# A three-layer graph network with a mixture-of-experts stage: the gather loop packs edges across target tiles

## The chip, the core and the metric

The kernel is one program on one core of a Trainium2 chip. The metric is the device time of one execution in microseconds. Before the change it is 4478.61 us, the median of three runs (4474.51 to 4481.25). The core has a matrix engine (TensorE, PE in the profile; its weight loads are PEld), VectorE (DVE), ScalarE (ACT), GpSimd (POOL), which here mostly writes indirect transfers, and SyncE (SP), which issues plain transfers. Each engine runs its own instruction stream, and streams meet at semaphores.

## The reference

Node features `x` are 6250 x 256, there are 100000 edges sorted by their target, and the weights are 256 x 256. What is computed, cut to what matters:

```
h = layernorm(x) @ W_in + b_in
deg = max(number of edges per target, 1)
for l in 0..2:
    agg = segment_sum(h[src], dst) / deg
    h = relu(agg @ W_agg[l] + h @ W_self[l] + b_hid[l])
x = x + h @ W_out + b_out
x = x + moe(layernorm(x))      # 6 experts, each row goes to its best 2
```

The kernel multiplies before it aggregates: each layer writes `g = h @ W_agg[l]` to memory, gathers rows of `g` by source node and sums them by target node.

## The kernel before, in words

Nodes lie in 49 tiles of 128. A preparation stage sorts the edge list into slots of 128 edges. A slot belongs to one target tile: each tile's run of edges is rounded up to whole slots, so there are 100000/128 rounded down plus 49 plus 3, that is 833 slots (`SLOTS`). Two paths write the table of records. GpSimd scatters 336 columns of it with single-element transfers (L549). VectorE builds one-hot columns (L1236, L1238) that TensorE multiplies into PSUM (L942) for the other 448. VectorE then adds both and decodes source (`slot_src`, L1256) and target row in the tile (`slot_tgt`, L1259), and one matrix product gives each slot's tile (`slot_node`, L1263).

Each of three layers then runs the gather loop over 49 steps of 17 slots (`RING = 17`):

- GpSimd issues for each slot one indirect transfer of 128 rows of `g` into one of 17 places of the ring `gath` (L568). It waits for `idx_ring` (17 columns of source numbers that ScalarE copies out of the table, L737 and L743) and for `summed`, TensorE's count of turns, which says that the place is free.
- TensorE waits for the transfer and for the one-hot matrix of the slot, and multiplies the one-hot matrix with the 128 x 257 place (256 features and a column of ones for the degree) into one of five PSUM banks (L968). Each fp32 product is two MATMUL instructions. Once a step it also does the product of `h` with `W_self` (L975), which ScalarE feeds (L741) and evacuates (L747).
- VectorE loads the tile numbers of 9 or 8 slots into registers (L1286), builds the next one-hot matrices (L1277) and adds each bank to `acc` at the slot's tile (L1296). A PSUM bank is free again when `drained` says so.

The order inside each engine is the order of the code. There is no scheduler, and what ties engines together is the set of waits above. After the loop `finish_layer` divides by the degree, adds the self term, transposes, applies relu and forms and stores the next `g`. After three layers the mixture-of-experts stage follows.

Of the kernel before, what the change touches and what calls it, by code (L numbers as in the profile page):

```python
# [29 lines left out]
SLOTS = EDGES // P + NT + 3  # L30
RING = 17
STEPS = SLOTS // RING
# [4 lines left out]
PW = SLOTS + 1  # L37
# [5 lines left out]
assert NT == BODIES * BODY == STEPS and SLOTS == STEPS * RING and COLS % PERM == 0  # L43
# [42 lines left out]
def gnn_moe(nc, x, tgt, gat, w_in, b_in, w_agg, w_self, b_hid, w_out, b_out,  # L86
# [12 lines left out]
    with ExitStack() as ctx:  # L99
# [3 lines left out]
        def sem(name):  # L103
# [11 lines left out]
        tables = sb("tables", [P, 2 * SLOTS])  # L115
        idx_ring = sb("idx_ring", [P, RING], I32)
# [31 lines left out]
        hT_self = misc[:, 4 * C:5 * C]  # L148
        hs3 = hT_self.rearrange("p (k c) -> p k c", k=KC)
# [4 lines left out]
        slot_tgt = tables[:, SLOTS:2 * SLOTS]  # L154
        slot_node = misc[0:1, 0:SLOTS].bitcast(I32)
# [23 lines left out]
        iota_h = gath[:, 2 * BODY * C:2 * BODY * C + PW // 2].bitcast(F16)  # L179
# [8 lines left out]
        past, dec_a, dec_b, dec_c, dec_e = (  # L188
            selfp[:, DEC0 + r * SLOTS:DEC0 + (r + 1) * SLOTS] for r in range(5))
        dec_d = dec_a  # L190
# [5 lines left out]
        clear = selfp[:, NT * C - SLOTS:NT * C].bitcast(I32)  # L196
        POS0 = AFTER + 4 * SC_COLS
        pos_hi, pos_lo = (selfp[:, POS0 + r * COLS:POS0 + (r + 1) * COLS] for r in range(2))
        assert POS0 + 2 * COLS <= NT * C - SLOTS and 11 * COLS >= DEC0 + 5 * SLOTS
# [88 lines left out]
        p_used = sem("p_used")  # L288
        past_ready = sem("past_ready")
        node_sum = sem("node_sum")  # L290
# [15 lines left out]
        idx_ready = sem("idx_ready")  # L306
# [59 lines left out]
        N_CONSTS = 8  # L366
        FFN_LOADS = 5 * EXPERTS + 1 + 4
        SPLIT = ((0, CUT), (CUT, SLOTS))
        block = ctx.enter_context(nc.Block())
# [14 lines left out]
        def _(sp):  # L384
# [30 lines left out]
            sp.wait_ge(consts, 7)  # L415
# [7 lines left out]
            sp.dma_start(scattered_recs, by_slot).then_inc(table_in, 16)  # L423
            with sp.Fori(0, LAYERS - 1) as l:
                with sp.Fori(0, BODIES) as i:
                    store_g(i, l * BODIES + i + BODIES)

# [7 lines left out]
            sp.wait_ge(drained, LAYERS * SLOTS + 4)  # L435
# [59 lines left out]
        def _(pool):  # L495
# [28 lines left out]
            pool.iota(iota_h, [[1, PW]], base=0, channel_multiplier=0,  # L524
# [3 lines left out]
                      allow_small_or_imprecise_dtypes=True).then_inc(consts, 1)  # L528
            pool.memset(eps_t[:, :], EPS).then_inc(consts, 1)
# [24 lines left out]
            def gather_layer(l):  # L554
# [4 lines left out]
                with pool.Fori(0, STEPS) as i:  # L559
                    n = l * STEPS + i  # L560
                    for b in range(RING):
                        if b == 0:
                            pool.wait_ge(idx_ready, n * 2 + 1)
# [279 lines left out]
        def _(pe):  # L843
            pe.sem_inc(summed, RING)
            for semaphore in credited:
                pe.sem_inc(semaphore, CREDIT)
# [751 lines left out]
```

## Time and profile before

| | before |
|---|---|
| median of 3 runs | 4478.61 us |
| profiled execution | 4475.08 us |
| its span, first to last instruction | 4473.3 us |
| mean granted TensorE clock | 0.766 of 2.4 GHz |
| PE busy | 3625.7 us (81%) |
| POOL busy | 3031.1 us (68%) |
| DVE busy | 2360.8 us (53%) |
| ACT busy | 556.1 us (12%) |
| chain that ended last | PE 33%, POOL 23%, issue 20%, DMA 17%, DVE 5% |

The busy share is an average over stages that have different limits, and a TensorE that waits for each transfer still shows long matmuls at the 1.2 GHz level of its clock. The chain is followed backwards from the last instruction; where it alternates between a transfer, its issue and the product that reads it, the slowest member has to be found from the spacing of the rows.

### The profile page before, as it was taken

The page shows a single profiled execution, that of the slowest core. Times are in us where ns is not written, and L with a number is a line of the kernel's source. Part 1 is how long each engine was busy: PE and PEld are TensorE (multiplying, and loading weights), DVE is VectorE, ACT ScalarE, POOL GpSimd, SP SyncE. Part 2 cuts the span into 40 slices and gives each one's busy share as a digit, 9 for nine tenths or more (in the row PEclk, how much of TensorE's full clock was granted, in tenths as well). Part 3 has the DMA queues.
Part 4 walks back from the last instruction along what each step waited for, and adds up shares of the span by engine and source line. Part 5 has one row for each costly group of instructions (what it writes and reads, how often), then busy time and mean ns, then how long its engine had stood idle before and what let it go on. Part 6 is the DMA issues. An engine that isn't in the chain of part 4 may idle for free.

```text
span 4473.3 us, 59992 instructions
## 1 busy us (share of the span) xinstructions
PE 3625.7 (81%) x12014; PEld 2006.8 (45%) x12014; DVE 2360.8 (53%) x5701; ACT 556.1 (12%) x1100; POOL 3031.1 (68%) x3129
## 2 busy tenths in 40 slices
PE   5799978878778888788878788887888887776994
PEld 2743333333333445343334334543343343465993
DVE  9089964444444444444444444444444444467666
ACT  0610000000000012000000001200000000031552
POOL 1777867777777764777777776577777777504662
PEclk8999977676777678766776777767776767787997
DMA  2100013333333333333333333333333333430226
GB/s 88 42 17 0 0 53 105 105 104 105 105 105 105 105 94 110 105 104 105 105 104 105 105 105 92 111 104 105 105 104 105 105 104 105 140 102 26 89 90 211
DMA packets 211773, 422.85 MB, mean 95 GB/s; under 512 B 60352, under 2 KB 124608, under 8 KB 211744
## 3 DMA queue, kind: packets, MB, share of 16 engines
q0 software_dynamic: 140688, 355.18, 27.5%
q1 hardware_dynamic: 64672, 60.93, 4.2%
q10 hardware_dynamic: 6384, 6.42, 0.4%
q8 instruction: 10, 0.16, 0.0%
q14 instruction: 19, 0.16, 0.0%
HBM read 375.99 MB, written 46.34 MB: 94 GB/s over the span
## 4 chain that ended last, share of the span: by engine, by line
PE 33%; POOL 23%; issue 20%; DMA 17%; DVE 5%; POOLq 1%; DVEq 1%; SPq 1%; ACT 0%; ACTq 0%
PE bank L968 19%; DMA gath<-g_rows,idx_ring 16%; POOL gath L568 14%; POOL records L549 9%; PE bank L1083 4%; PE bank L975 2%; PE bank L902 2%; PE bank L1094 2%; DVE selfp L1183 1%; DVE acc L1296 1%; DMA hT_all<-expert_rows 1%; PE bank L890 1%; PE bank L1014 1%; PE bank L1071 1%; PE bank L1056 0%
## 5 line engine op out<-in xcount | busy, mean ns | idle before, releaser
L568 POOL DMA_INDIRECT gath<-g_rows,idx_ring x2499 | 2367.3, 947 | 766.6 <-issue 520.5
L968 PE MATMUL bank<-gath,onehot 128*128 128x257 f32 x4998 | 2357.5, 575 | 623.5 <-DMA gath<-g_rows,idx_ring 419.1
L968 PEld LDWEIGHTS bank<-gath,onehot 128*128 128x128 f32 x4998 | 1055.9, 256 | 1881.9 <-DVE acc L1296 1183.7
L1296 DVE TENSOR_TENSOR acc<-acc,bank 128x257 f32 x2499 | 1053.4, 422 | 1226.4 <-PE bank L968 1018.5
L1277 DVE TENSOR_TENSOR onehot<-bank,tables 128x1152 f32<-128x1152 f32 (+1 forms) x294 | 379.5, 1291 | 518.2 <-PE bank L968 354.4
L549 POOL DMA_INDIRECT records<-selfp x336 | 393.9, 1172 | 200.8 <-issue 104.3
L942 PE MATMUL bank<-selfp 128*128 128x512 f16 (+1 forms) x1792 | 353.8, 342 | 0.0
L1236 DVE TENSOR_SCALAR selfp<-gath,selfp,tables 128x128 f16<-128x128 f16 x896 | 232.8, 297 | 116.0 <-PEq L936 116.0
L747 ACT COPY selfp<-bank 128x256 f32 x147 | 54.8, 372 | 1894.5 <-PE bank L975 1894.5
L975 PE MATMUL bank<-ws,misc 128*128 (+1 forms) x588 | 241.6, 556 | 0.0
L942 PEld LDWEIGHTS bank<-selfp 128*128 128x128 f16 x1792 | 139.9, 97 | 213.8 <-DVE selfp L1238 139.0
L1083 PE MATMUL bank<-acc 128*128 128x128 f32 x1664 | 204.3, 276 | 0.2 <-DVE acc L1506 0.2
L902 PE MATMUL bank<-wg,onehot 128*128 128x256 f32 (+1 forms) x784 | 181.7, 387 | 25.8 <-DVE selfp L1352 17.3
L975 PEld LDWEIGHTS bank<-ws,misc 128*128 128x128 f32 x588 | 180.1, 306 | 47.1
L1083 PEld LDWEIGHTS bank<-acc 128*128 128x128 f32 x1664 | 195.5, 193 | 0.7 <-DVE acc L1506 0.6
L817 ACT COPY acc<-hT_all 128x1796 f32 x104 | 175.4, 1689 | 123.6 <-DVE gath L1524 122.0
L1238 DVE TENSOR_SCALAR selfp<-gath,selfp 128x834 f16<-128x834 f16 x448 | 189.4, 423 | 0.0
L902 PEld LDWEIGHTS bank<-wg,onehot 128*128 128x128 f32 x784 | 148.0, 193 | 51.5 <-issue 32.3
L1514 DVE TENSOR_SCALAR acc<-bank,acc 128x128 f32<-128x128 f32 x416 | 126.8, 347 | 66.5 <-PE bank L1083 66.5
L743 ACT COPY idx_ring<-tables 128x8 int32 x147 | 29.2, 199 | 1054.6 <-PE bank L968 1054.6
L631 POOL DMA_INDIRECT expert_rows<-gath,onehot x104 | 103.3, 993 | 38.4 <-issue 30.1
L606 POOL DMA_INDIRECT gath<-features,onehot x104 | 100.9, 970 | 40.3 <-issue 24.4
(212 smaller groups left out, 1571.5 us busy)
## 6 DMA issues: line engine op xcount, KB each, us to landing
gath<-g_rows,idx_ring POOLq DMA_INDIRECT x2499, 2.7
g_rows<-gath SPq DMA_DIRECT2D x21, 896.0 KB, 4.1
hT_all<-expert_rows SPq DMA_DIRECT2D x14, 896.0 KB, 11.6
acc<-in_x SPq DMA_DIRECT2D x7, 896.0 KB, 11.0
misc<-in_x SPq DMA_DIRECT2D x7, 896.0 KB, 5.0
features<-gath SPq DMA_DIRECT2D x7, 896.0 KB, 4.1
out_rows<-selfp ACTq DMA_DIRECT2D x7, 896.0 KB, 9.1
records<-selfp POOLq DMA_INDIRECT x336
```

The source lines that it names most:

```text
L549: pool.indirect_dma_start(rec_dram, bass.IndirectOffsetOnAxis(ap=sc_slot[:, c:c + 1], axis=0), sc_rec[:, c:c + 1], None).then_inc(scattere ...
L568: pool.indirect_dma_start(gath3[:, b, 0:C], None, g_dram, bass.IndirectOffsetOnAxis(ap=idx_ring[:, b:b + 1], axis=0))\
L817: act.copy(wbuf[b % WBUFS], experts[:, bass.ds(expert * WEXP, WEXP)])\
L902: ins = pe.matmul(banks[G_BANK[q]][:, (t - a) * C:(t - a + 1) * C], hr4[:, t, k], wg[:, bass.ds(w * (KC * C) + k * C, C)], start=(k == 0), ...
L942: ins = pe.matmul(banks[2 * part + k][:, 0:z - a], p_lo[:, b, part], p_hi[:, b, a:z], start=False, stop=False, skip_group_check=True)
L968: pe.matmul(banks[bank_of(b)][:, 0:AW], onehot3[:, b], gath3[:, b], start=True, stop=True).then_inc(summed, 1)
L975: ins = pe.matmul(banks[5][:, 0:C], hs3[:, k], ws[:, bass.ds(l * (KC * C) + k * C, C)], start=(k == 0), stop=(k == KC - 1))
L1083: ins = pe.matmul(banks[2 + 2 * w + b % 2][:, m * P:(m + 1) * P], wbuf[b % WBUFS][:, at:at + P], src[b % 2][:, k * P:(k + 1) * P], start=( ...
L1236: nc.vector.tensor_scalar(p_lo[:, b, part], iota_h[:, 0:P], pos_lo[:, at], value[:, at], ALU.is_equal, ALU.mult)
L1238: nc.vector.tensor_scalar(p_hi[:, b], iota_h, pos_hi[:, at], None, ALU.is_equal).then_inc(p_ready, 1)
L1277: nc.vector.tensor_tensor(onehot3[:, a:z], iota_p.unsqueeze(1).to_broadcast([P, z - a, P]), slot_tgt[:, bass.ds(i * RING + a, z - a)].unsq ...
L1296: nc.vector.tensor_tensor(acc[:, row], acc[:, row], banks[bank_of(b)][:, 0:AW], ALU.add)\
```

## The change

Slots no longer belong to one tile. The 100000 edges are packed without gaps into 782 slots (`SLOTS = -(-EDGES // P)`), so a slot may hold the end of one tile's run and the start of the next. What TensorE and VectorE work through is now a list of 833 turns (`TURNS`); a turn is a pair of a slot and a tile, and there are at most 782 + 48 real ones. A slot that crosses a tile border is multiplied twice, with two one-hot matrices.

- GpSimd issues 782 transfers a layer instead of 833. Its loop is written out in full, reads source numbers straight from the table and waits for one semaphore, `freed`.
- TensorE has 833 turns as before. For each it loads the slot's place in the ring into a register, waits for `turn_go`, and reads `gath` at that place.
- ScalarE, written out too, waits for each transfer, counts it in `landed`, loads from a table the last turn of the slot 8 back (`LAG`), waits until TensorE has done it, and counts `freed`.
- SyncE loads the slot number of each turn, waits until it has landed, and counts `turn_go`.
- ScalarE's two copies into `idx_ring` are gone, its copies of `h` run three steps ahead in 7 places, and the evacuation of the self product moves to VectorE (after the 14th add of a step).
- The preparation builds tables per turn: a count per tile, products with `past` inside the loop over table columns, and, after the records are decoded, 7 + 7 transposes and 30 products that form `turn_key`. GpSimd waits only for `slot_src` (`src_ready`), the rest for `slots_ready`.

```diff
-SLOTS = EDGES // P + NT + 3
+SLOTS = -(-EDGES // P)
 RING = 17
-STEPS = SLOTS // RING
+GSTEPS = SLOTS // RING
+TURNS = 833
+STEPS = TURNS // RING
+LAG = 8
+HS = 7
@@ SyncE
+            def start_turns(l):
+                with sp.Fori(0, STEPS) as i:
+                    for b in range(RING):
+                        at = sp.value_load(turn_slot[:, bass.ds(i * RING + b, 1)], ...)
+                        sp.wait_ge(landed, l * SLOTS + at + 1)
+                        sp.sem_inc(turn_go, 1)
@@ GpSimd
-                        if b == 0:
-                            pool.wait_ge(idx_ready, n * 2 + 1)
...
-                        go(pool, summed, n * RING + (b + 1))
-                        pool.indirect_dma_start(
-                            gath3[:, b, 0:C], None, g_dram,
-                            bass.IndirectOffsetOnAxis(ap=idx_ring[:, b:b + 1], axis=0))\
-                            .then_inc(gathered[b], 16)
+                for j in range(SLOTS):
+                    go(pool, freed, l * SLOTS + (j + 1))
+                    pool.indirect_dma_start(
+                        gath3[:, j % RING, 0:C], None, g_dram,
+                        bass.IndirectOffsetOnAxis(ap=slot_src[:, j:j + 1], axis=0))\
+                        .then_inc(gathered[j % RING], 16)
@@ ScalarE
+                def stage_self(i):
+                    if i >= HS:
+                        act.wait_ge(self_done, CREDIT + l * STEPS + (i - HS + 1))
+                    act.copy(hT_self[i % HS], hT_all[:, i * C:(i + 1) * C]).then_inc(selfT_ready, 1)
+                for i in range(3):
+                    stage_self(i)
+                for j in range(SLOTS):
+                    if j % RING == 0:
+                        stage_self(j // RING + 3)
+                    act.wait_ge(gathered[j % RING], (l * GSTEPS + (j // RING + 1)) * 16)
+                    act.sem_inc(landed, 1)
+                    if j >= LAG:
+                        last = act.value_load(slot_last[:, j - LAG:j - LAG + 1], ...)
+                        act.wait_ge(summed, l * TURNS + last + (RING + 1))
+                        act.sem_inc(freed, 1)
@@ TensorE
-                        pe.wait_ge(gathered[b], n * 16 + 16)
...
-                        pe.matmul(banks[bank_of(b)][:, 0:AW], onehot3[:, b], gath3[:, b],
-                                  start=True, stop=True).then_inc(summed, 1)
+                            place = nc.values_load(turn_place[:, bass.ds(i * RING + b, 1)], ...)
+                            pe.wait_ge(turn_go, n * RING + (b + 1))
...
+                            pe.wait_ge(drained, n * RING + (b + 1))
+                            pe.matmul(banks[bank_of(b)][:, 0:AW], onehot3[:, b],
+                                      gath[:, bass.ds(place, AW)],
+                                      start=True, stop=True).then_inc(summed, 1)
@@ VectorE, preparation: ahead of the columns 14 operations on 49 x 1, then between groups of columns
+            table_columns(0, 1)
...
+            table_columns(1, 3)
+            dve.wait_ge(turn_tables, 1)
...
+            for c in range(4):
+                make_pick(c)
...
-            link(nc.vector.tensor_tensor(slot_src, dec_ci, dec_ei, ALU.add))
+            nc.vector.tensor_tensor(slot_src, dec_ci, dec_ei, ALU.add).then_inc(src_ready, 1)
...
+            dve.wait_ge(keys_summed, 1)
+            for k, (a, z) in enumerate(TSPLIT):
+                link(nc.vector.tensor_copy(turn_key[:, a:z], banks[k][:, 0:z - a]))
@@ VectorE, gather loop
+                        if b == RING - 4:
+                            dve.wait_ge(self_done, CREDIT + n + 1)
+                            nc.vector.tensor_copy(selfp[:, bass.ds(i * C, C)], banks[5][:, 0:C])\
+                                .then_inc(self_evac, 1)
```

TensorE, in the gather loop before, second and third slot of a step (`L967` is the wait, `L968` the product):

```order
L967 REGISTER_ALU [waits gathered1]
L968 MATMUL bank1<-gath,onehot 128x257 [waits drained]
L967 REGISTER_ALU [waits gathered2]
L968 MATMUL bank2<-gath,onehot 128x257 [waits drained]
```

TensorE, in the gather loop now, first two turns of a step (`turn_rows` holds the tables that are read into registers):

```order
L1079 TENSOR_LOAD turn_rows
L1083 ISA
L1085 ISA [waits turn_go]
L1090 ISA [waits drained,onehot_ready]
L1090 MATMUL bank0<-gath,onehot 128x257
L1079 ISA
L1079 TENSOR_LOAD turn_rows
L1083 REGISTER_ALU
L1090 ISA [waits drained,turn_go]
L1090 MATMUL bank1<-gath,onehot 128x257
```

Each turn now has a register load and two more register instructions ahead of its product, and the wait for the transfer has become one for `turn_go`.

ScalarE, in the gather loop before, one step of 17 slots:

```order
L737 ISA [waits summed]
L737 COPY idx_ring<-tables 128x9
L740 REGISTER_ALU
L741 ISA [waits self_done]
L741 COPY misc<-hT_all 128x256
L742 REGISTER_ALU
L743 ISA [waits summed]
L743 COPY idx_ring<-tables 128x8
L746 REGISTER_ALU
L747 REGISTER_ALU [waits self_done]
L747 COPY selfp<-bank5 128x256
```

ScalarE now, three slots (10 to 12 of a layer); of these there are 782 a layer:

```order
L811 TENSOR_LOAD turn_rows [waits summed,gathered10]
L811 ISA x2
L813 ISA
L811 TENSOR_LOAD turn_rows [waits summed,gathered11]
L811 ISA x2
L813 ISA
L811 TENSOR_LOAD turn_rows [waits summed,gathered12]
L811 ISA x2
L813 ISA
```

The copies of numbers went away, and each slot now costs the engine one load and a few register instructions, with a wait for the transfer and one for TensorE.

## Rows read from the trace of the kernel before

**Rows 1.** Page, busiest groups: busy us, mean ns, idle us, what ended it.
```profile
L568 POOL DMA_INDIRECT gath<-g_rows,idx_ring x2499 | 2367.3, 947 | 766.6 <-issue 520.5
L968 PE MATMUL bank<-gath,onehot 128*128 128x257 f32 x4998 | 2357.5, 575 | 623.5 <-DMA gath<-g_rows,idx_ring 419.1
```

**Rows 2.** Windows: us; PE, PEld, DVE, ACT, POOL busy; clock; DMA; GB/s.
```profile
240.00:596.00 356.00, 356.00 (x1799) 141.07 (x1798) 355.92 (x1345) 10.35 (x1) 285.85 (x224) 1.00 0.02 3
2843.00:3885.00 1042.00, 845.99 (x1861) 411.02 (x1860) 467.31 (x929) 55.68 (x194) 785.77 (x830) 0.70 0.36 105
```

**Rows 3.** Timeline of POOL, first and last gathers: start, us, what, idle before.
```profile
614.89 0.99 POOL L568 DMA_INDIRECT gath<-g_rows,idx_ring  x1 [1.32 <-ACT idx_ring L743]
618.23 0.95 POOL L568 DMA_INDIRECT gath<-g_rows,idx_ring  x1 [2.35 <-issue]
...
2838.80 0.99 POOL L568 DMA_INDIRECT gath<-g_rows,idx_ring  x1 [1.16 <-issue]
...
3880.51 0.95 POOL L568 DMA_INDIRECT gath<-g_rows,idx_ring  x1 [0.30 <-issue]
```

**Rows 4.** Timeline of PE around self products, at either clock level.
```profile
630.85 1.91 PE L975 MATMUL bank<-ws,misc 128*128 x4
632.56 2.13 PE L968 MATMUL bank<-gath,onehot 128*128 128x257 f32 x6
634.88 0.70 PE L968 MATMUL bank<-gath,onehot 128*128 128x257 f32 x2 [0.19 <-DMA gath<-g_rows,idx_ring]
```

**Rows 5.** Source line L968, its own durations (min/median/max).
```profile
L968 PE MATMUL bank<-gath,onehot x4998: 377/635/792, 617.9 to 3883.9; 128*128 128x257 f32 x200
```

**Rows 6.** Register loads on DVE's sequencer, 8 and 9 words, one by one.
```profile
L1286 DVEq TENSOR_LOAD <-misc x1: 617/617/617, 695.2 to 695.2; - x1
L1286 DVEq TENSOR_LOAD <-misc x1: 851/851/851, 705.0 to 705.0; - x1
L1286 DVEq TENSOR_LOAD <-misc x1: 1853/1853/1853, 2103.6 to 2103.6; - x1
L1286 DVEq TENSOR_LOAD <-misc x1: 2073/2073/2073, 2113.4 to 2113.4; - x1
```

**Rows 7.** Timeline of DVE around those loads in the gather loop.
```profile
2103.50 0.42 DVE L1296 TENSOR_TENSOR acc<-acc,bank 128x257 f32 x1 [0.82 <-PE bank L968]
2105.81 1.36 DVE L1277 TENSOR_TENSOR onehot<-bank,tables 128x1152 f32<-128x1152 f32 x1 [1.89 <-PE bank L968]
...
2107.72 0.42 DVE L1296 TENSOR_TENSOR acc<-acc,bank 128x257 f32 x1 [0.23 <-DVE acc L1296]
...
2115.71 1.22 DVE L1277 TENSOR_TENSOR onehot<-bank,tables 128x1024 f32<-128x1024 f32 x1 [2.31 <-PE bank L968]
```

**Rows 8.** Page, transfer issues: count, us from issue to landing.
```profile
gath<-g_rows,idx_ring POOLq DMA_INDIRECT x2499, 2.7
```

**Rows 9.** Timeline of POOL in the preparation: a late scatter, a slow one.
```profile
247.85 1.00 POOL L549 DMA_INDIRECT records<-selfp  x1 [1.39 <-issue]
...
592.69 1.28 POOL L549 DMA_INDIRECT records<-selfp  x1 [0.31 <-issue]
...
600.15 0.96 POOL L549 DMA_INDIRECT records<-selfp  x1 [0.30 <-issue]
613.44 0.13 POOL L557 MEMSET gath<- 128x17 f32 x1 [12.33 <-DVEq L1266]
```

**Rows 10.** Timeline of DVE at the end of the preparation.
```profile
594.94 0.42 DVE L1238 TENSOR_SCALAR selfp<-gath,selfp 128x834 f16<-128x834 f16 x1
599.15 0.69 DVE L1247 TENSOR_SCALAR selfp<-bank 128x512 f32<-128x512 f32 x1 [3.22 <-PE bank L909]
...
605.38 1.03 DVE L1252 TENSOR_TENSOR selfp<-selfp 128x833 f32<-128x833 f32 x1 [3.76 <-DMA selfp<-records]
...
608.39 1.03 DVE L1256 CUSTOM_DVE_ANT_0 tables<-selfp 128x1666 uint16<-128x1666 uint16 x1
```

**Rows 11.** Timeline of DVE at the end of layer 3.
```profile
3884.80 0.42 DVE L1296 TENSOR_TENSOR acc<-acc,bank 128x257 f32 x1 [0.88 <-PE bank L968]
```

More of the change, by code:

```diff
@@ L153, in gnn_moe @@
         slot_src = tables[:, 0:SLOTS].bitcast(I32)
[L154 to L155 removed]
+        turn_key = tables[:, SLOTS:SLOTS + TURNS]
+        turn_node, turn_place, turn_slot, slot_last = (turn_rows[32 * r:32 * r + 1, :]
+                                                       for r in range(4))
         stats = misc[:, BODY * C - NT * 6:BODY * C]
@@ L305, in gnn_moe @@
         ones_ready = sem("ones_ready")
-        idx_ready = sem("idx_ready")
+        landed = sem("landed")
+        freed = sem("freed")
+        turn_go = sem("turn_go")
         gathered = [sem(f"gathered{b}") for b in range(RING)]
@@ L932, in _ @@
             pe.wait_ge(g_evac, CREDIT + NPAIR * BODIES)
+            pe.wait_ge(turns_counted, 1)
+            pe.matmul(banks[4][0:NT, 0:1], lower_eq[0:NT, 0:NT], run_f[:, 0:1], start=True, stop=True)\
+                .then_inc(turns_summed, 1)
             for part in range(2):
@@ new lines, in _ @@
+            for k, (a, z) in enumerate(SPLIT):
+                pe.matmul(banks[4 + k][:, 0:z - a], step_h[0:NT, :], past_slots[0:NT, a:z],
+                          start=True, stop=True)
+                pe.matmul(banks[6 + k][:, 0:z - a], ones_h[0:NT, :], past_slots[0:NT, a:z],
+                          start=True, stop=False)
+                ins = pe.matmul(banks[6 + k][:, 0:z - a], below_h[0:NT, :], at_slots[0:NT, a:z],
+                                start=False, stop=True)
+            ins.then_inc(slot_tables, 1)
@@ new lines, in _ @@
+            pe.wait_ge(tile_t_ready, 1)
+            pe.wait_ge(local_t_ready, 1)
+            for c, (a, z) in enumerate(CHUNKS):
+                pe.wait_ge(pick_ready, c + 1)
+                for k, (ta, tz) in enumerate(TSPLIT):
+                    for part, values in enumerate((local_t, tile_t)):
+                        ins = pe.matmul(banks[k][:, 0:tz - ta], values[0:z - a, c * P:(c + 1) * P],
+                                        picks[c % 4][0:z - a, ta:tz], start=(c == 0 and part == 0),
+                                        stop=False)
+                ins.then_inc(pick_used, 1)
@@ new lines, in _, with table_columns @@
+            dve.sem_inc(p_ready, 1)
+            def table_columns(first, last):
+                with dve.Fori(first, last) as i:
+                    for b in range(PERM):
+                        dve.wait_ge(p_used, i * PERM + (b + 1))
+                        at = bass.ds(i * PERM + b, 1)
+                        for part, value in enumerate((part_a, part_b)):
+                            nc.vector.tensor_scalar(p_lo[:, b, part], iota_h[:, 0:P], pos_lo[:, at],
+                                                    value[:, at], ALU.is_equal, ALU.mult)
+                        nc.vector.tensor_scalar(p_hi[:, b], iota_h[:, 0:PW], pos_hi[:, at], None,
+                                                ALU.is_equal).then_inc(p_ready, 1)
```

306 lines of the change are left out of this document (213 added, 93 removed).

## The prediction

> **What bounds the kernel now.** I read the windows by stage first, then the spacing of one engine's rows inside the long stage, and the page's groups last.
>
> The windows [rows 2] split the span. The gather loop of layer 3 is shown there; it takes 1042 us, and there are three like it, so some 3130 of 4473.3 us lie in them. In such a window PE is 81% busy, POOL 75%, DVE 45%, so no share names the bound. The page [rows 1] points to PE and POOL alike: 2357.5 and 2367.3 us busy.
>
> The spacing decides. In layer 3 the first gather is issued at 2838.80 and the last at 3880.51 [rows 3]: 1041.71 us for 832 intervals, 1.252 us each. That is 0.95 us of issuing and a gap of 0.30 us, and the gap is there whether its releaser is called "issue" or PE. POOL thus never waits for the ring; it runs at its own pace. TensorE's share is inflated by latency. At the 1.2 GHz level four self products take 1.91 us [rows 4] with one lasting 0.635 us [rows 5], so they start (1.91 - 0.635) / 3 = 0.425 us apart, and a turn of two matmuls needs 0.85 us; at 2.4 GHz even an isolated turn takes 0.70 us [rows 4]. Both are well under 1.252. GpSimd's issue is the bound of the gather loop, and one transfer is worth 1.252 us.
>
> In the preparation DVE is busy 355.92 of 356 us [rows 2]. The scatters run beside it to about 601.1 us [rows 9], and the records come back and let DVE go on at 605.38 after 3.76 us of idleness [rows 10].
>
> **The change part by part.**
>
> Fewer gathers. 833 - 782 = 51 a layer, 153 in all, at 1.252 us: -191.6 us. The instruction is the same, and beside its transfer POOL issues what it did before, one semaphore wait and one tick.
>
> TensorE's turns. Still 833 a layer, but they must now fit into 781 x 1.252 = 978 us: 1.174 us a turn. New in each is a register load. The trace has no one-word load and none on TensorE. On DVE nine words took 2.073 us and eight took 1.853 [rows 6], so a word adds 0.22 us and 0.09 us is fixed: one word is about 0.31 us. (Two loads at other places of the table took 0.617 and 0.851 us for the same 8 and 9 words, with 0.23 us between them.) The ends: 0.22 us, if all of it goes by the word; 1.85 us, if none does. I take 0.31, as both pairs differ by about one fifth of a microsecond a word. Around the load DVE's sequencer spent 0.1 us before (add at 2103.50, load at 2103.6) and 0.36 us after it (load ends 2105.45, one-hot at 2105.81) [rows 6, 7]. So the sequencer chain of a turn is 0.31 + 0.46 = 0.77 us. The load at 2103.6 ran while the add of 0.42 us was still working, so I count it beside the matmuls and not behind them. A turn then costs the larger of 0.77 and 0.85 us; with a self product in every step (17 x 0.85 + 4 x 0.425) / 17 = 0.95 us even at 1.2 GHz. Under 1.174, so nothing on the path. The Trainium skill (DMA: Bandwidth & Descriptors, Latency and other measured facts) gives a floor of some 600 ns for such a load; the eight-word load of 617 ns agrees with it. By that page one word costs 0.60, the chain 1.06 us, and the sum stays, but the room falls from 0.40 to 0.11 us and the slow rival below would be about twice as likely.
>
> ScalarE's and SyncE's chains. ScalarE does per slot the wait, `landed`, a load, the wait on `summed`, `freed`: again 0.77 us, against 1.252. SyncE has one such chain per turn, 0.77 against 1.174. They run beside each other. The hops cost latency, not pace: about 0.4 us from landing to product, once at each end of a layer. Queued behind ScalarE's wait for `summed` is the next `landed`, and with it SyncE and TensorE. That wait looks 8 slots back, 10 us at POOL's pace, so it holds only when TensorE is 10 us late. GpSimd waits for `freed` of 17 slots back, which needs the landing of slot 9 back: 9 x 1.252 = 11.3 us against 2.7 us from issue to landing [rows 8] and roughly one for the hops. No stall.
>
> VectorE in the loop. A step has 17 adds of 0.42 with 0.23 us between them, gaps of 1.89 and 2.31 us with the loads, one-hots of 1.36 and 1.22 us [rows 7], and new the self copy, counted like an add: 18 x 0.65 + 4.20 + 2.58 - 0.46 = 18.0 us. The step now lasts 17 x 1.174 = 20.0 us. It fits, with 2 us to spare instead of 3.9 (21.3 - 17.4). Nothing added, but this is what is late next.
>
> The end of each layer. At most 782 + 48 = 830 turns are real, so three or more empty ones follow the last transfer. Before, the last add started 4.3 us after the last issue [rows 3, 11]. Now come 0.4 us of hops and 3 turns at 0.65 (DVE's pace) to 0.85 us (PE's): 2.4 to 3.0 us, three times: +8 us.
>
> The preparation. DVE's wide operation of each of the 448 columns is 52 elements shorter (0.42 us for 834 elements [rows 10], so at most 0.03 us each, nearer 0.01: -4 us) and eight columns are now built before the input layers (8 x 0.79 = -6 us, 355.92 us for 448 columns [rows 2]). It pays in the loop about 7 small operations (2 us), turn tables (3 + 3 + 1 us, by the 0.69 us of a 512-wide pass [rows 10]) and four picks (1.7 us): +11 us. The net is near zero, and 3.76 us of idleness cover it; without that cover it costs what it exceeds. A scatter there takes 1.28 + 0.31 us [rows 9], two of DVE's columns, and may get slightly quicker with them. GpSimd then starts after `slot_src`, whose last operation ends at 609.4 [rows 10], not at 613.44 [rows 9]: -4 us, and some for narrower passes. The 30 products and 14 transposes behind it delay TensorE's first turn by some 15 us after GpSimd's start, but the ring takes 17 transfers (21 us) meanwhile. I take -5, ends -12 and +10.
>
> Sum against the profiled execution (4475.08 us, span 4473.3; the median 4478.61 is 3.5 higher): 4475.1 - 191.6 + 8 - 5 = 4286.5. Between this and the same on the median, 4288.
>
> **The rivals.**
>
> A, slower. TensorE's sequencer cannot run the load beside the array. Then an isolated turn costs 0.70 + 0.77 = 1.47 us even at 2.4 GHz [rows 4], 833 of them 1225 us, 247 more than 978, three times 741: about 5030 us. It decides from 1.25 us a turn; a load of over 0.79 us (1.25 - 0.46) does the same, in ScalarE's and SyncE's chains too. For it: no row shows a load on TensorE, and eight words have taken 1.85 us. Against it: the overlap on DVE. 9%.
>
> B, part of the gain lost. In the written-out scatters a gap was 1.39 us instead of 0.30 [rows 9], and this came twice in 336, 112 apart. GpSimd's gathers are now written out as well. Once per 112 gathers is 7 a layer, 7 x 1.09 x 3 = 23 us; two or three times as often, by instructions, 46 to 69 us: 4311 to 4357. VectorE's thin room of 2 us in 20 and its four banks push the same way. Against it: the rest of the scatters kept their 0.30 us gaps. The Trainium skill (Runtime: NRT & Kernel Launch, Instruction fetch mechanics) says that straight code is fetched ahead and hidden; by that rule the term is zero, and no run here yet tells what those two gaps were. 16%.
>
> C, no gain. The relay through ScalarE and SyncE, not the issue, sets the pace: a round trip over 11.3 us stretches every interval, and 1.33 us a slot gives back all. 4475 us. Against it are the 2.7 us to landing [rows 8]: 3%.
>
> **How the numbers follow.** My forecast has 72%, its own range is 4268 to 4308 (preparation's ends and the tails). With B to 4350 and the lower end at 4265 the range holds 8 in 10. Faster: 72 + 16 = 88%; within 0.2%, about what a measurement of this kernel can tell from no change: 3%; slower: 9%.
>
> **What would show it.** Right: 2346 gathers, 1.25 us apart, last minus first 978 us in each layer; register loads on PE, ACT and SP of about 0.3 us; `freed` never the releaser of a gather; first gather near 610 us. The granted clock in the gather windows may move from 0.70 without changing the time. Wrong: gathers released by ACT or PE for longer than 0.30 us, loads near or over 0.8 us, a PE turn spaced over 1.17 us on average, or gaps over 1 us on POOL at a regular count.

## The result and the profile of the changed kernel

The changed kernel takes 4280.25 us (median of 4 runs, 4276.98 to 4281.57) against 4476.56 us of the kernel before on the same chip (4 runs, 4472.53 to 4481.25): a ratio of 0.956, 95% interval 0.9543 to 0.9577. The forecast was 4288 us with a range of 4265 to 4350. The profiled execution took 4276.98 us, its span 4275.2 us, against 4473.3 us of span before: 198.1 us less.

The page of the changed kernel, its groups of instructions (busy us, mean ns of one, then idle time before them and what ended most of it). They answer to [rows 1]:

```profile
L622 POOL DMA_INDIRECT gath<-g_rows,tables x2346 | 2218.5, 946 | 718.4 <-ACTq L814 650.9
L1090 PE MATMUL bank<-gath,onehot 128*128 x4998 | 1994.2, 503 | 794.1 <-SPq L477 482.6
L1487 DVE TENSOR_TENSOR acc<-acc,bank 128x257 f32 x2499 | 1053.8, 422 | 968.3 <-PE bank L1090 737.9
```

2346 transfers instead of 2499, each with the old 0.946 us. The matmuls are as many as before and their releaser is now SyncE's `turn_go` (L477), so TensorE waits for landings. ScalarE's line 814 is named behind 650.9 us of GpSimd's idle time. That is no new wait, as the next view shows. GpSimd's timeline, the first transfers of layer 1 and the last of layer 3 (start, us, engine, line, idle before), as [rows 3] before:

```profile
605.45 0.34 POOL L617 MEMSET gath<- 128x17 f32 x1 [8.42 <-DVE tables L1440]
606.84 1.36 POOL L622 DMA_INDIRECT gath<-g_rows,tables  x1 [1.05 <-issue]
610.20 0.95 POOL L622 DMA_INDIRECT gath<-g_rows,tables  x1 [2.00 <-issue]
...
3680.41 0.94 POOL L622 DMA_INDIRECT gath<-g_rows,tables  x1 [0.30 <-issue]
3681.66 0.94 POOL L622 DMA_INDIRECT gath<-g_rows,tables  x1 [0.30 <-issue]
```

The gap is 0.30 us whoever ended it. ScalarE's 650.9 us are 2137 such gaps, the longest of them 0.31 us. No transfer in a loop of the changed kernel follows the one before by over 1.30 us, but for the second of layer 1 (3.36), and that one is as late in the kernel before (3.34).

The windows of the three gather loops (us; then busy time of PE, its weight loads, DVE, ACT and POOL, the granted clock, the DMA share and GB/s), to be read beside [rows 2]:

```profile
606.00:1590.00 984.00, 727.62 (x1896) 373.97 (x1897) 490.06 (x988) 19.79 (x50) 739.85 (x782) 0.83 0.36 105
1657.00:2638.00 981.00, 723.47 (x1858) 367.47 (x1858) 482.30 (x975) 18.19 (x45) 739.30 (x782) 0.83 0.37 105
2705.00:3687.00 982.00, 710.59 (x1860) 357.35 (x1860) 483.02 (x976) 18.19 (x45) 739.32 (x782) 0.85 0.37 105
```

Where the 198.1 us went, from the starts of the first and last gather and of the last add of each layer in both traces:

| stretch | before | after | difference |
|---|---|---|---|
| start to first gather | 614.89 | 606.84 | -8.05 |
| first to last gather, layers 1, 2, 3 | 1043.81, 1041.85, 1041.71 | 978.53, 976.22, 976.27 | -196.35 |
| last gather to last add, three times | 4.10, 4.08, 4.29 | 6.16, 6.23, 6.28 | +6.20 |
| last add to next first gather, twice | 64.51, 65.56 | 65.82, 65.58 | +1.33 |
| last add to the end | 588.54 | 587.28 | -1.26 |

So the gain is the loops', and nearly all of the loops' is that of the transfers left out: 153 x 1.25 = 191.3 us. The other 5 us are the 2343 intervals that are left, each 0.002 us shorter (1.250 where it was 1.252).

### The profile page after: what moved, and what is told of

The parts are those of the page before. It is cut to its first block, busy times and chain, and to the rows that moved or that the text cites. A ratio compares the mean times of both kernels' runs of the same rounds, so it can differ in the third digit from the quotient of the medians.

```text
span 4275.2 us, 95608 instructions
## 1 busy us (share of the span) xinstructions
PE 3246.4 (76%) x12066; PEld 1875.8 (44%) x12067; DVE 2418.5 (57%) x5888; ACT 447.9 (10%) x664; POOL 2876.5 (67%) x2978
## 4 chain that ended last, share of the span: by engine, by line
DMA 47%; PE 13%; POOL 13%; issue 13%; ACTq 8%; DVE 4%; SPq 1%; POOLq 0%; DVEq 0%; ACT 0%
DMA gath<-g_rows,tables 45%; POOL records L609 9%; ACTq L811 7%; PE bank L1206 4%; POOL gath L622 4%; PE bank L973 2%; PE bank L1217 2%; PE bank L1090 1%; DVE selfp L1303 1%; DMA hT_all<-expert_rows 1%; ACTq L813 1%; PE bank L961 1%; PE bank L1137 1%; PE bank L1194 1%; PE bank L1179 0%
## 5 line engine op out<-in xcount | busy, mean ns | idle before, releaser
L622 POOL DMA_INDIRECT gath<-g_rows,tables x2346 | 2218.5, 946 | 718.4 <-ACTq L814 650.9
L1090 PE MATMUL bank<-gath,onehot 128*128 x4998 | 1994.2, 503 | 794.1 <-SPq L477 482.6
L1090 PEld LDWEIGHTS bank<-gath,onehot 128*128 128x128 f32 x4998 | 943.2, 227 | 1821.1 <-issue 1790.0
L801 ACT COPY misc<-hT_all 128x256 f32<-128x256 f32 x147 | 58.6, 404 | 2834.0 <-DMA gath<-g_rows,tables 1558.5
L1376 DVE TENSOR_SCALAR selfp<-gath,selfp,tables 128x128 f16<-128x128 f16 x896 | 245.2, 325 | 2.1 <-PE bank L1017 1.9
L1098 PE MATMUL bank<-ws,misc 128*128 (+1 forms) x588 | 211.8, 498 | 0.0
L1378 DVE TENSOR_SCALAR selfp<-gath,selfp 128x782 f16<-128x782 f16 x448 | 196.1, 438 | 0.0
L1098 PEld LDWEIGHTS bank<-ws,misc 128*128 128x128 f32 x588 | 152.6, 259 | 33.4
L1217 PE MATMUL bank<-acc 128*128 128x256 f32 x416 | 107.0, 380 | 0.0
```

The lines of the kernel that those rows point to most:

```text
L622: pool.indirect_dma_start(gath3[:, j % RING, 0:C], None, g_dram, bass.IndirectOffsetOnAxis(ap=slot_src[:, j:j + 1], axis=0))\
L1090: pe.matmul(banks[bank_of(b)][:, 0:AW], onehot3[:, b], gath[:, bass.ds(place, AW)], start=True, stop=True).then_inc(summed, 1)
L1098: ins = pe.matmul(banks[5][:, 0:C], hs3[r][:, k], ws[:, bass.ds(l * (KC * C) + k * C, C)], start=(k == 0), stop=(k == KC - 1))
L1376: nc.vector.tensor_scalar(p_lo[:, b, part], iota_h[:, 0:P], pos_lo[:, at], value[:, at], ALU.is_equal, ALU.mult)
L1378: nc.vector.tensor_scalar(p_hi[:, b], iota_h[:, 0:PW], pos_hi[:, at], None, ALU.is_equal).then_inc(p_ready, 1)
```

## The experiments

All kernels are the changed kernel with the edit that is shown. Theory T is the prediction's: GpSimd's issue sets the loops, and everything else runs beside it. The ratios are to the kernel before, run on the same chip. On the chips of the experiments that kernel took 4467 to 4468 us, not 4476.56, while the expectations start from the changed kernel's 4280 us. So a time below is compared by its ratio, with the changed kernel's 0.956, or by its trace. The two runs of experiment 6 in which nothing changed show what the changed kernel takes there: 4274 us.

### 1. Put the transfers back, keep the rest

```diff
+SPARES = 52
...
                         .then_inc(gathered[j % RING], 16)
+                    if j % 15 == 7:
+                        k = j // 15
+                        if k:
+                            go(pool, spare_in, (l * SPARES + k) * 16)
+                        pool.indirect_dma_start(
+                            win[:, 0:C], None, g_dram,
+                            bass.IndirectOffsetOnAxis(ap=slot_src[:, j:j + 1], axis=0))\
+                            .then_inc(spare_in, 16)
```

> The changed kernel, with 52 transfers more in each layer (52 of its 782 slots are fetched a second time, into a piece of on-chip memory that nothing reads in these stages), 156 in all: 2502 transfers, three more than the kernel before had. Everything behind the transfers keeps its packed order of 833 turns. Theory T (GpSimd's issue of a transfer, 1.25 us each, sets the length of the gather loops): 156 x 1.25 = +195 us, so 4280 + 195 = 4475 us, the time of the kernel before. Rival R1 (the loops became shorter because TensorE ran at a higher granted clock, 0.83 to 0.85 in them against 0.70 to 0.71 before, or because fewer slots pass through the ring of 17): the slots and the clock stay those of the changed kernel, so the time stays near 4280 to 4300 us. For the clock itself: if it rose because the turns come closer together, the clock of the loops falls some way back, as the turns are thinned out by the additional transfers; if it rose because of the packed order or the relay through ScalarE and SyncE, it stays at 0.83 to 0.85.

Measured: 4468.73 us, a ratio of 1.000 to the kernel before (0.9986 to 1.0013). The loops are 1043.29, 1041.33 and 1041.30 us, those of the kernel before within 0.6 us. The packed order, the tables and the relay bring nothing by themselves that this run can tell (0.14%, some 6 us); the number of transfers is the gain. R1 falls. The windows of its three loops:

```profile
603.00:1650.00 1047.00, 775.56 (x1892) 397.33 (x1893) 488.88 (x984) 19.79 (x50) 788.80 (x834) 0.77 0.37 105
1717.00:2762.00 1045.00, 771.50 (x1856) 395.21 (x1856) 482.22 (x973) 18.19 (x45) 788.52 (x834) 0.77 0.37 105
2829.00:3875.00 1046.00, 755.89 (x1858) 387.44 (x1858) 483.07 (x975) 18.19 (x45) 788.50 (x834) 0.79 0.37 105
```

The granted clock is 0.77 to 0.79, between 0.70 to 0.71 before and 0.83 to 0.85. So part of the rise goes with the closer turns. The rest is there at the loop length of before, and belongs to something else in the new form (the order of the turns, the relay or the self products; no run separates them). Neither part is worth time here.

### 2. Start the gathers late

```diff
-            pool.wait_ge(src_ready, 1)
+            pool.wait_ge(slots_ready, 1)
```

> One wait changed: GpSimd starts the gathers of layer 1 not when the source rows are decoded, but when the keys of the turns are ready too. In the changed kernel the first gather is issued at 606.84 us and the keys are ready at about 619 us, while the first turn starts at 621.27 us. Theory T (the start of GpSimd's row of transfers sets the end): the first gather moves to about 619.5 us or a little behind, +13 us, all of it in the total: 4293 us (4291 to 4297). Rival R2 (the transfers in flight ahead of the first turn do nothing, as the turns set the pace and catch up on their own): less than 3 us, 4280 to 4283.

Measured: 4289.20 us, ratio 0.9595 (0.9573 to 0.9617). In its trace the first gather is issued at 621.02 us, 14.2 us later than in the changed kernel, and the loops are unchanged (978.55, 976.32, 976.35). Its span is 11.7 us longer: 14.2, less 2.1 us by which the two stretches between its layers are shorter and 1.1 in the one behind them, plus 0.7 in the loops and tails. So the early start counts nearly in full, as T has it. The time is 2 us below the range given, which started from 4280 us; by the ratios the kernel lost 0.35%, some 16 us. R2 falls.

### 3. How long is the relay's way?

```diff
-LAG = 8
+LAG = 15
```

> The same with 15 back: GpSimd can be two transfers ahead of the last reported landing. This measures the way. Theory T: from the issue of a transfer to its landing 2.7 us after the 0.95 of the instruction begin, ScalarE's answer and GpSimd's wake some 0.4 us each: a way of 4.0 to 4.5 us, so 2.0 to 2.25 us for a transfer where it was 1.25, +1760 to +2350 us: 6040 to 6630 us, with GpSimd idle 1.05 to 1.30 us ahead of each transfer and ScalarE's report named as what ended it. If the way is shorter than 2.5 us, nothing changes: 4280 us.

Measured: 6376.00 us. GpSimd's timeline in it:

```profile
903.02 0.94 POOL L622 DMA_INDIRECT gath<-g_rows,tables  x1 [1.93 <-ACTq L814]
904.46 0.94 POOL L622 DMA_INDIRECT gath<-g_rows,tables  x1 [0.49 <-issue]
907.25 0.94 POOL L622 DMA_INDIRECT gath<-g_rows,tables  x1 [1.86 <-ACTq L814]
```

Two transfers start every 4.2 to 4.3 us (903.02 to 907.25), 2.15 us each over the loop. So the way from issue over landing and ScalarE back to GpSimd takes 4.3 us, as T expected (4.0 to 4.5), and the changed kernel leaves 11.3 us for it. This is how a released wait looks that counts: 1.9 us before it, not 0.30. Rival C of the prediction is possible in this design and was far from this kernel.

### 4. Less room, and what appeared then

```diff
-LAG = 8
+LAG = 13
```

> ScalarE frees the place of the slot 13 back, where it was 8 back, when a landing arrives; so GpSimd can be four transfers ahead of the last landing that was reported, where it was nine. Theory T (from issue to reported landing some 4.0 to 4.5 us, under 4 x 1.25 = 5.0): no change, 4280 us, within 0.2%. Rival R3 (the way through ScalarE takes more than 5 us, or jitters by as much): each transfer then costs a quarter of that way, 4280 + 2346 x (way / 4 - 1.25); for 6 us that is +586 us.

Measured: 4313.92 us (0.9647, 0.9625 to 0.967). T's "no change" is missed: the three loops are 38.5 us longer than in the changed kernel. R3's hundreds are far off. GpSimd's timeline in it shows where:

```profile
869.61 0.95 POOL L622 DMA_INDIRECT gath<-g_rows,tables  x1 [0.30 <-ACTq L814]
870.86 0.94 POOL L622 DMA_INDIRECT gath<-g_rows,tables  x1 [0.30 <-ACTq L814]
872.10 0.95 POOL L622 DMA_INDIRECT gath<-g_rows,tables  x1 [0.30 <-ACTq L814]
874.94 0.94 POOL L622 DMA_INDIRECT gath<-g_rows,tables  x1 [1.89 <-ACTq L814]
```

One transfer comes 1.6 us late, and this returns every 122.8 us, 22 times: 22 x 1.6 = 35 us, and five smaller delays of 0.1 to 1.3 us, outside this row, are the rest. Between two of them lie 97 transfers (97 x 1.25 + 1.6 = 122.9), not the 98 that the next expectation says. The profile names ScalarE, wrongly. The report of the place that this transfer needs was passed on at 871.75 us, by ScalarE's own records, and GpSimd's sequencer took up its next instruction only at 874.73 us. I thought first of where the code lies (theory S), and the next run set it against a step with a little more room:

```diff
-LAG = 8
+LAG = 12
```

> ScalarE frees the place of the slot 12 back, where it was 13 back in the earlier run and 8 in the changed kernel. The run with 13 back took 4314 us, and in its trace GpSimd's next instruction comes 1.6 us late 22 times, every 98 transfers (122.8 us), although the place had been reported free 3 us before; this pattern isn't in the changed kernel. Theory S (the late instructions come from where the code of this build lies, and not from the thin slack): any number of slots back may show them or not; with 12 back the way of 4.3 us has 6.25 us of room, so the time is 4280 us without them, and 4312 to 4318 with all of them. Rival R4 (the thin slack makes them, step by step): they are fewer or shorter than with 13 back, 4280 to 4300 us.

Measured: 4282.03 us (0.9587, 0.9571 to 0.9603), 8 us more than the unchanged kernel of experiment 6 on the same chip, and 22 x 0.36 = 8. Theory S falls, as it has the late transfers either whole or not at all. They are there, again 22 and 97 apart, but shorter; GpSimd's timeline at one:

```profile
1232.67 0.95 POOL L622 DMA_INDIRECT gath<-g_rows,tables  x1 [0.30 <-issue]
1234.28 0.94 POOL L622 DMA_INDIRECT gath<-g_rows,tables  x1 [0.66 <-ACTq L814]
```

0.36 us are lost where 1.6 were: 1.25 less, one interval of room. R4 holds. With that in mind the same place can be found in the trace of the changed kernel. GpSimd's sequencer passes its `freed` waits ahead of the transfers (at the start of layer 1 every 0.63 us, while a transfer goes out every 1.25), so transfers stand ready in front of the engine. Every 97 transfers the sequencer stands still: 3.00 us from one of its waits to the next, at 742.7, 863.7, 985.0 us and so on. The ready transfers cover it, and no gap on POOL shows it. With 13 back GpSimd can be only four transfers ahead of the last report, the sequencer has nearly nothing ready, and 1.6 us come out.

### 5. A thicker relay on ScalarE

```diff
                     if j >= LAG:
+                        last = act.value_load(slot_last[:, j - LAG:j - LAG + 1],
+                                              min_val=0, max_val=TURNS - 1)
                         last = act.value_load(slot_last[:, j - LAG:j - LAG + 1],
                                               min_val=0, max_val=TURNS - 1)
```

> ScalarE reads its register for the place to be freed twice in a row for each slot: 774 loads more in a layer, on the relay and nowhere else; it reads 8 slots back again. Theory T (a load takes 0.27 us with 0.15 us of register work behind it; ScalarE needs 0.77 us for a slot of 1.25 us): 0.77 + 0.45 = 1.22 us for a slot, just within 1.25, so no change, 4280 us; at 1.30 us it would be + 2346 x 0.05 = +117 us. It also changes the length of ScalarE's code and nothing of GpSimd's: by theory S of the run before, GpSimd's late instructions may appear, and 36 us with them.

Measured: 4445.56 us (0.9953, 0.9937 to 0.997). T's "no change" is missed: at its other figure, 1.30 us a slot, it gave +117 us, and the loops alone are 153.5 us longer. A second read costs ScalarE 0.53 to 0.54 us with its register work and its test, not 0.45: its records of a slot are 1.29 to 1.31 us long, and about every fourteenth 1.59. The mean interval of the gathers is 1.323, 1.322 and 1.302 us, and the ends of the layers are 18 us longer. Read backwards, ScalarE with one read needs 1.30 - 0.53 = 0.77 us a slot, the prediction's number; where its slots follow each other at once in the changed kernel, they take 0.75 to 0.76. It also shows how near the relay is to being the bound: 0.54 us more in it a slot, and of a gain of 4.4% there is 0.5% left.

The least room on the other side, looking only 4 slots back:

```diff
-LAG = 8
+LAG = 4
```

> ScalarE looks 4 slots back, where it looked 8 back, before it passes on the next landing. The last sum of a slot must then be done 5.0 us after its landing was reported, where it had 10 us. Theory T (TensorE is 1 to 3 us behind the landings, more for a moment at the four products with its own row of tiles, and GpSimd has several transfers ready in its queue, which cover what is late for a moment): no change, 4280 us, within 0.2%. Rival R6 (TensorE is often over 5 us behind, above all where slots are shared): ScalarE reports late, TensorE starts later yet, and each such place costs 1 to 3 us: + 49 x 3 x 1 to 3 us would be 4430 to 4720 us.

Measured: 4275.53 us (0.9566, 0.955 to 0.9582). No difference from 8, so R6 falls: TensorE is never late enough for ScalarE's look at the sums to cost time.

### 6. The register read on TensorE

Two runs read TensorE's place two and three times without using the additional values.

```diff
+                            place = nc.values_load(
+                                turn_place[:, bass.ds(i * RING + b, 1)],
+                                engines=(mybir.EngineType.PE,), min_val=0, max_val=(RING - 1) * AW,
+                                skip_runtime_bounds_check_because="a place in the ring")
                             place = nc.values_load(
```

> TensorE's sequencer reads the place of each turn from the table twice, so 2499 loads more. The second is thrown away. Theory T (the load runs beside the array's work; the sequencer's chain of a turn was 0.80 us where turns were saturated, and a load costs about 0.33 us): 1.13 us a turn, under the 976.3 / 833 = 1.172 us that the transfers give: no change or a little more, 4280 to 4290 us, with a longer tail at the end of a layer (turns that share a slot come later). Rival A of the prediction (the load is not overlapped with the array, so a turn costs 0.85 + 0.30, and now 1.45 us): 2499 x (1.45 - 1.172) = +695 us.

> The same with three loads a turn. Theory T: 0.80 + 2 x 0.33 = 1.46 us a turn, over the 1.172 us that the transfers give, so TensorE's sequencer becomes the bound: + 2499 x (1.46 - 1.172) = +720 us, 5000 us (4950 to 5100), and GpSimd waits on ScalarE's report of free places. Rival A (loads and array one behind the other): 0.85 + 0.90 = 1.75 us a turn, +1445 us, 5725 us.

```diff
+                            nc.values_load(
+                                turn_place[:, bass.ds(i * RING + b, 1)],
+                                engines=(mybir.EngineType.PE,), min_val=0, max_val=(RING - 1) * AW)
                             place = nc.values_load(
```

> TensorE's sequencer reads the place of each turn twice, the second time with a test of its range behind it, so that the read stays in the program (in the two runs before with two and three plain reads, the reads whose value isn't used are not in the trace; they had changed nothing). On ScalarE a read with such a test took 0.54 us (0.27 load, 0.15 register work, 0.02 test, gaps), and ScalarE with two of them a slot needed 1.31 us where it needed 0.77. Theory T (the reads run beside the array's work; the sequencer's chain of a turn is 0.80 us): 0.80 + 0.54 = 1.34 us a turn against 1.172 that the transfers give: 2499 x 0.17 = +420 us, 4700 us (4650 to 4760). Rival A of the prediction (the reads are behind the array's 0.85 us a turn, not beside it): 0.85 + 0.30 + 0.54 = 1.69 us a turn, +1295 us, 5575 us.

Measured: 5037.09 us (ratio 1.1273, 1.1254 to 1.1291). The loads and a stretch of saturated turns in this kernel's trace (line, operation, count, min/median/max ns; then the timeline of PE and its weight loads):

```profile
L1079 PEldq TENSOR_LOAD <-turn_rows x2499: 294/302/495, 615.2 to 4447.2; - x193
L1082 PEldq TENSOR_LOAD <-turn_rows x2499: 294/302/323, 616.1 to 4447.8; - x193
```

```profile
900.28 1.22 PE L1093 MATMUL bank<-gath,onehot 128*128 x2 [0.22 <-SPq L477]
901.74 1.22 PE L1093 MATMUL bank<-gath,onehot 128*128 x2 [0.25 <-SPq L477]
```

Turns start 1.46 us apart at the low clock, and the array works in 1.22 of them. Only 0.22 to 0.25 us of the sequencer's chain, two loads of 0.30 us and a test among it, lie outside the array's work. So the loads run beside it, and the array's time and the chain's are not a sum: rival A's 1.69 us and 5575 us fall. T's 1.34 us and 4700 us were too low: the additional read took 0.68 us of the chain (0.54 on ScalarE), what is left is 0.79. (That 5037 us is near the 5030 of rival A in the prediction is chance: that was the price of one read in line with the array, and this is two reads beside it.) The total agrees with the measured turn: the loops are 693 us longer and the three ends, now 29 to 31 us, 70 us. TensorE's chain is thus a bound close behind: 0.79 us now, 1.17 available, and every 0.1 us over that costs 250 us.

### 7. What does a transfer's time consist of?

Half the rows, and in another kernel half the bytes of each row. Half of the edges or of the columns is left out of the sums in them, and the ring is filled with ones ahead of each layer.

```diff
-                        gath3[:, j % RING, 0:C], None, g_dram,
-                        bass.IndirectOffsetOnAxis(ap=slot_src[:, j:j + 1], axis=0))\
+                        gath3[0:P // 2, j % RING, 0:C], None, g_dram,
+                        bass.IndirectOffsetOnAxis(ap=slot_src[0:P // 2, j:j + 1], axis=0))\
```

> Each transfer fetches 64 rows where it fetched 128; the other half of the ring keeps ones, so the sums leave out half of the edges. Of the time of a transfer on GpSimd (0.95 us and a gap of 0.30): Theory P (it is set up row by row): 0.5 to 0.6 us and the same gap, 0.8 to 0.9 us for a slot, so GpSimd is no longer the bound, and the loops fall to what TensorE's sequencer needs, 0.80 to 0.85 us for each of 833 turns: 670 to 710 us a layer, 4280 - 3 x 285 = 3425 us (3380 to 3600). Theory Q (it is a fixed price of a transfer): 0.95 us, 4280 us.

```diff
+            half_rows = g_dram.rearrange("r (h c) -> (r h) c", h=2)
...
-                        gath3[:, j % RING, 0:C], None, g_dram,
+                        gath3[:, j % RING, 0:C // 2], None, half_rows,
```

> Each transfer fetches 128 rows of 128 elements where they had 256, from a view of half rows, so half the bytes; the sums of the other half of the columns and the sources are left out or wrong ones. Theory T (the pace is GpSimd's work for a transfer, which doesn't know of bytes): 0.95 us and 0.30 us as before, 4280 us, 4275 to 4290, with issue to report a little under 2.77 us. Rival R5 (the pace is that of the bytes: 131 KB in 1.25 us are 105 GB/s): 0.63 us for a slot, and the loops fall to what TensorE needs, 3400 to 3500 us.

Measured: 4176.39 and 4277.29 us. GpSimd's group in the pages of the two:

```profile
L622 POOL DMA_INDIRECT gath<-g_rows,tables x2346 | 2111.8, 900 | 718.2 <-issue 630.9
```

```profile
L623 POOL DMA_INDIRECT gath<-g_rows,tables x2346 | 2213.9, 944 | 718.9 <-issue 667.6
```

Half the rows take 0.900 us instead of 0.946, half the bytes 0.944, and the gap stays. The intervals are 1.205 and 1.248 us. T holds against R5. Of P and Q it is nearly all Q, though Q's 4280 us is missed: the loops are 107 us shorter than in the changed kernel. If rows count evenly, a transfer has a price of its own of 0.85 us and a gap of 0.30, and 64 rows add 0.046. Packing fuller transfers is the right lever; thinner ones win little.

## Why the prediction was right, and where its steps missed

**The bound and the main term.** Predicted: 153 transfers at 1.252 us, -191.6 us, nothing in their place. Measured: 153 x 1.25. Experiment 1 gives the same time back when they are added, and experiment 7 shows that bytes have hardly a part in it (0.002 us for half of them). Missed by 5 us: the ordinary interval is 1.252 us in the loops before and 1.250 after, and 1.250 in experiment 1 too, so it belongs to the new form of the kernel and not to the number of its transfers; which part of the form was not tried.

**The reads.** Predicted: 0.31 us for one word. Measured 0.301 us on TensorE, 0.277 on ScalarE and 0.268 on SyncE, from the loads of the changed kernel:

```profile
L1079 PEldq TENSOR_LOAD <-turn_rows x2499: 295/301/498, 615.3 to 3686.4; - x193
...
L811 ACTq TENSOR_LOAD <-turn_rows x2322: 272/277/480, 621.8 to 3684.5; - x194
...
L474 SPq TENSOR_LOAD <-turn_rows x2499: 261/268/471, 619.4 to 3686.2; - x193
```

The fixed part and the price of a word taken from DVE's slow pair of loads [rows 6] gave it to within 0.04 us, and luck had a part in that. The prediction took the two pairs for one rule, but the same line through the fast pair (0.617 and 0.851 us) gives one word a time below zero: 0.617 - 7 x 0.234 = -1.0 us. What parts the pairs is the place of their first word (last section). The gap between the pairs should have widened the estimate. The 600 ns floor that the Trainium skill (DMA: Bandwidth & Descriptors, Latency and other measured facts) has for such a load is not seen here; the traces decide, and the room in TensorE's chain is 1.17 - 0.80 = 0.37 us, not 0.11. Where turns follow each other at once in the changed kernel, their weight loads start 0.80 us apart (629.02, 629.80, 630.61): predicted 0.77.

**The relay.** Its two chains and its room were right: 0.77 us on ScalarE (experiment 5), a way of 4.3 us (experiment 3) against the 2.7 plus "roughly one" of the prediction, 11.3 available. "`freed` never the releaser" was put too strictly: the profile names it behind 2137 gaps of 0.30 us, and these are the engine's own.

**The end of a layer.** Predicted +2.4 to +3.0 us each, +8 in all; measured +2.06, +2.15 and +1.99. The last adds of layer 3 start 0.8 us apart, which is TensorE's chain (VectorE's timeline):

```profile
3686.34 0.42 DVE L1487 TENSOR_TENSOR acc<-acc,bank 128x257 f32 x1
3687.15 0.42 DVE L1487 TENSOR_TENSOR acc<-acc,bank 128x257 f32 x1 [0.39 <-PE bank L1090]
3687.94 0.42 DVE L1487 TENSOR_TENSOR acc<-acc,bank 128x257 f32 x1 [0.36 <-PE bank L1090]
```

**The preparation.** This step failed in its size. Predicted: net zero on VectorE and -5 for GpSimd's start, so a first gather near 610 us; measured -8.05, at 606.84. The rows of VectorE and GpSimd:

```profile
594.54 2.49 POOL L609 DMA_INDIRECT records<-selfp  x1 [0.30 <-issue]
```

```profile
594.71 1.49 DVE L1424 TENSOR_SCALAR misc<-onehot,selfp 128x833 f16<-128x833 f16 x4
...
601.27 0.97 DVE L1436 TENSOR_TENSOR selfp<-selfp 128x782 f32<-128x782 f32 x1 [0.52 <-DMA selfp<-records]
...
604.15 0.97 DVE L1440 CUSTOM_DVE_ANT_0 tables<-selfp 128x1564 uint16<-128x1564 uint16 x1
```

VectorE's own work did net to little: its last wide operation of a column ends at 594.8 us against 595.36 [rows 10]. But VectorE wasn't the bound there, as its 3.76 us of idleness had shown [rows 10]: the scatters were. The last is issued at 594.54 instead of 600.15 [rows 9], since they start 1.468 us apart on the mean instead of 1.484, times 335. It takes 2.49 us itself instead of 0.96, so the records come only 4.1 us earlier (601.27 against 605.38), and with the 4 us that were predicted this is the 8. The prediction wrote that a scatter "may get slightly quicker" and gave it no term. The idleness that was called a cover is down to 0.52 us, so of the next microsecond added on VectorE there, about half should be felt (not run).

**VectorE's thin room.** Nothing came of it: 17 adds, loads, one-hots and the copy fit, and 49% of the window is busy.

**Rival A** (9%): refuted by the turns 0.80 us apart above, where it asks for 1.47, and by experiment 6. **Rival C** (3%): refuted by experiment 3; the way is 4.3 us. **Rival B** (16%) was half right in what it saw and wrong in what it made of it. There is a regular standstill on GpSimd's sequencer, of 3.0 us every 97 transfers, longer than the 1.39 us gap it went by. The 1.39 us gaps [rows 9] look to be of the same kind, by their places: they stand ahead of scatters 114 and 226, and 112 further on is the second gather of layer 1, the late one in both kernels. The standstill isn't tied to written-out code: the trace of before, with its loop of 17, has it too, at 749.2 and 870.2 us, 97 transfers apart, and it is covered in both kernels. Nor is it the fetching of code. Between 640 and 1640 us of the trace before, with eight standstills in that stretch, one DMA queue alone has packets, and it is not one of those that the page names "instruction":

```profile
q0 software_dynamic: 38345, 104.75, 36.4%
```

And with 64 rows in each transfer (experiment 7) the same instructions stand still every 112 transfers instead of every 97. By the rule of the Trainium skill (Runtime: NRT & Kernel Launch, Instruction fetch mechanics) that straight code is fetched ahead, the term was zero, and the time agrees.

**The sum.** Predicted -188.6 us on the profiled execution, measured -198.1. The 9.5 us are 3 at the start, 5 in the pace and 1.8 at the ends of the layers; the stretches between and behind the layers, counted at nothing, are +1.3 and -1.3.

## What to carry to other kernels

When an engine issues at its own pace (the same small gap before each instruction, whatever its releaser), count its instructions: each one removed is worth its interval, until the next chain is the longest, and that chain is measured by thickening it, as with the reads here. Give a relay room beyond its mean: 5.0 us for a way of 4.3 was not enough, because a standstill of 3 us that no gap shows needs ready work in front of the engine; 6.25 us left 0.36 us of it, so one interval more (7.5 us) should cover it, which was not run. To find out whether a wait counts, look at its longest, not at its sum: 2137 waits of 0.30 us were none.

## What the runs showed of the hardware

- GpSimd's sequencer stands still for 3.00 us at every 97th indirect transfer of 128 rows. The count stays at 97 when the pace is slower (every 129 us at 1.32 us a transfer in experiment 5) and when the rows are half as long; it is 96 in experiment 1, with its additional transfers, and 112, with 3.35 us, when there are 64 rows. It is neither time nor instructions nor bytes that are counted; what it is stays open.
- TensorE's granted clock in the gather loops rose from 0.70 to 0.71 before to 0.83 to 0.85, with the same matmuls in a shorter time. In kernels of the new form it is lower where the loops are longer: 0.77 to 0.79 with 52 transfers added (loops of 1041 to 1043 us), 0.61 in experiment 6 (1203 to 1217 us) and 0.55 in experiment 3 (1677 to 1680 us). The first of these has the loop length of before at a higher clock, so the spacing of the turns is not all. PE's busy time fell from 844 to 846 us a loop to 711 to 728, with no effect on the total.
- A read of 8 words on VectorE takes 0.61 us in one step of four and 1.85 us in the others, and of 9 words 0.85 or 2.07, in both kernels; the short ones are those whose first word lies at a multiple of four words in the table. One word takes 0.27 to 0.30 us. A kernel whose VectorE is the bound might gain up to 1.2 us a read by it, an estimate from these durations that wasn't tried here.
- A read that the program doesn't use is dropped; a range test on it keeps it and costs as much again: 0.54 us for both on ScalarE, 0.68 on TensorE.
